# Input of the next group loaded into the columns of h during the dense stage, token pieces placed by a slot's room on VectorE, and exponentials placed apart from their readers

## What was changed

1. The input of a group is loaded into rows 0 to 12 of h, not into xg: for group g + 1 in the last stage of group g, quad 0 in the slot of i = 16 once the first 32 matmuls of fc1 are through (they are the last readers of quad 0's columns), quad 1 at i = 24 after all 64. Each load is split into four by columns. The last group leaves it out. The first group's load waits for the constants that h holds at first.
2. The table of pieces is made anew: the gathers' sums go by a slot's time as before, all other pieces by the room that a slot has on VectorE (0.2 to 3.5). The mix steps have six slots, not three. Order within the chains of a tile is kept.
3. The weights' exponential and its normalization, and the attention's exponentials with what follows, get new places; the distance from `expa` to `pT0` goes from 0.02 to 0.04 of a tile.

```diff
--- before.py
+++ after.py
@@ -53,7 +53,7 @@
 CHUNK_MODES = 12
 PIECE = CHUNK_MODES * 64
 
-MODE_SLOTS = {"f3": (2, 5), "mix": (1, 3, 5), "ts": (5,), "hi": (2, 5), "t3": (3, 7)}
+MODE_SLOTS = {"f3": (2, 5), "mix": (0, 1, 2, 3, 4, 5), "ts": (5,), "hi": (2, 5), "t3": (3, 7)}
 STEP_SLOTS = STEPS + LAG_W
 LAST_SLOTS = STEPS + LAG_T2 + 3
 
@@ -149,12 +149,14 @@
         sp.dma_start(cst[:, :], d["consts"]).then_inc(s_const, 16)
         sp.dma_start(h[:, 0:544], d["setup"]).then_inc(s_const, 16)
         sp.dma_start(ffn.cst, d["consts2"]).then_inc(ffn.s_const, 16)
-        sp.wait_ge(s_init, 2)
 
         def load_x(g, q):
 
-            sp.dma_start(xg[32 * q:32 * q + 12, 0:PX], d["x"][bass.ds(g * 24 + q * 12, 12), :]).then_inc(s_x[q], 16)
-            sp.dma_start(xg[32 * q + 12:32 * q + 13, 0:PX], d["ones"]).then_inc(s_x[q], 16)
+            for u in range(4):
+                at = slice(u * (PX // 4), (u + 1) * (PX // 4))
+                sp.dma_start(h[0:12, q * PX + u * (PX // 4):q * PX + (u + 1) * (PX // 4)],
+                             d["x"][bass.ds(g * 24 + q * 12, 12), at]).then_inc(s_x[q], 16)
+            sp.dma_start(h[12:13, q * PX:(q + 1) * PX], d["ones"]).then_inc(s_x[q], 16)
 
         def layer_norm(g, st):
 
@@ -193,16 +195,10 @@
                     src = o3[row:row + 1, (n % 2) * BANK:(n % 2 + 1) * BANK]
                     sp.dma_start(dst, src.rearrange("p (j x) -> p j x", x=P)).then_inc(s_out[n % 2], 16)
 
-        def tower(g, slots):
+        def tower(g, slots, ahead=True):
             slot = ffn.slots(sp, ffn.sp_event, g, slots)
             for st in range(LAYERS):
                 layer_norm(g, st)
-                if st == 0:
-                    for q in range(QUADS):
-                        if not isinstance(g, int) or g > 0:
-                            sp.wait_ge(s_y, g * (STAGES * STEPS))
-                            sp.nop(nofuse=True)
-                        load_x(g, q)
                 for i in range(STEP_SLOTS):
                     if i == LAG_T1 + 1:
                         conv_bias(g, st)
@@ -212,22 +208,32 @@
                 for name in MODE_SLOTS:
                     for n in MODE_SLOTS[name]:
                         if name == "mix":
-                            for k in (n - 1, n):
-                                if k < 3:
-                                    mixed(g, st, k)
-                                    piece(st, k + 3)
+                            k = n * 6 // N_MIX
+                            if k < 3:
+                                mixed(g, st, k)
+                                piece(st, k + 3)
                         slot()
             layer_norm(g, LAYERS)
             for i in range(LAST_SLOTS):
                 n = i - LAG_T2
                 if 3 <= n < STEPS + 3 and n % 2 == 1:
                     store_rows(g, (n - 3) // 2)
+                if n % 8 == 1 and n > 8 and ahead:
+                    q = n // 8 - 1
+                    sp.wait_ge(s_fc1, g * (PAIRS * 8) + 32 * (q + 1))
+                    sp.nop(nofuse=True)
+                    load_x(g + 1, q)
                 slot()
 
+        sp.wait_ge(s_prepc, 2)
+        sp.wait_ge(s_init, 3)
+        for q in range(QUADS):
+            load_x(0, q)
         tower(0, ORDER_0)
         tower(1, ORDER_1)
-        with sp.Fori(2, GROUPS) as g:
+        with sp.Fori(2, GROUPS - 1) as g:
             tower(g, ORDER_G)
+        tower(GROUPS - 1, ORDER_G, ahead=False)
         ffn.tail(sp, ffn.sp_event)
 
 
@@ -244,8 +250,7 @@
         pe.wait_ge(s_const, 32)
         for l in range(4):
             mm(bank(0)[:, l * P:(l + 1) * P], convT[:, l * P:(l + 1) * P], cbd, start=True, stop=True)
-        mm(bank(1)[0:32, 0:P], fc0T, cbd, start=True, stop=True)
-        mm(bank(1)[32:64, 0:P], fc0T, cbd, start=True, stop=True).then_inc(s_prep, 1)
+        mm(bank(1)[0:32, 0:P], fc0T, cbd, start=True, stop=True).then_inc(s_prep, 1)
         pe.wait_ge(s_prepc, 2)
         pe.wait_ge(ffn.s_const, 16)
 
@@ -266,11 +271,10 @@
                     pe.wait_ge(s_sq, sg + i - 1)
                 y = y_bank[0 if kind == "last" else i % 2]
                 if kind == "first":
-                    rows = slice(32 * q, 32 * q + 32)
                     if r == 0:
-                        pe.wait_ge(s_x[q], g * 32 + 32)
-                    for j, blk in enumerate(pixels(xg, 0, r)):
-                        last = mm(y[:, j * P:(j + 1) * P], blk[rows], wx[rows, :], start=True, stop=True)
+                        pe.wait_ge(s_x[q], g * 80 + 80)
+                    for j, blk in enumerate(pixels(h, q, i)):
+                        last = mm(y[:, j * P:(j + 1) * P], blk[0:32], wx[0:32, :], start=True, stop=True)
                 else:
                     if r == 0:
                         pe.wait_ge(s_aD, ab - A_FWD + A_T3 + 2 * (q + 1))
@@ -599,11 +603,12 @@
     @block.vector
     def _(dve):
         V = nc.vector
-        V.memset(xg[:, :], 0.0).then_inc(s_init, 1)
+        V.memset(h[0:32, 544:QUADS * PX], 0.0).then_inc(s_init, 1)
         V.memset(wx[:, :], 0.0).then_inc(s_init, 1)
         dve.wait_ge(s_init, 2)
         dve.wait_ge(s_prep, 1)
-        V.tensor_copy(wx[0:64, :], bank(1)[0:64, 0:P]).then_inc(s_prepc, 1)
+        V.tensor_copy(wx[0:32, :], bank(1)[0:32, 0:P]).then_inc(s_prepc, 1)
+        V.memset(h[0:32, 0:544], 0.0).then_inc(s_init, 1)
         dve.wait_ge(ffn.s_const, 16)
 
         def stage(kind, g, st, slot):
@@ -862,8 +867,8 @@
        + ["pick%d%s" % (n, x) for n in range(3) for x in ("eq", "mul", "sum")])
 JOBS = ["hT", "qkv", "att", "ctx", "res1", "h1T", "qpk", "sim0", "sim1",
         "h1Tq", "qT", "kT", "s0", "s1", "pT0", "o0", "pT1", "o1", "oT", "res2"]
-POST = [("h1Tq", 1.0), ("qT", 1.1), ("kT", 1.35), ("s0", 1.45), ("s1", 1.55), ("expa", 2.1), ("pT0", 2.12),
-        ("o0", 2.15), ("pT1", 2.18), ("o1", 2.21), ("oT", 2.25), ("res2", 2.3), ("ln2", 2.33), ("store", 2.45)]
+POST = [("h1Tq", 1.0), ("qT", 1.1), ("kT", 1.35), ("s0", 1.45), ("s1", 1.55), ("expa", 1.83), ("pT0", 1.87),
+        ("o0", 1.9), ("pT1", 1.93), ("o1", 1.96), ("oT", 2.0), ("res2", 2.05), ("ln2", 2.08), ("store", 2.2)]
 LINKS = {"ln1": 11, "best": 2, "index": 1, "sub": 1, "norm": 2, "o0": 1, "o1": 1, "ln2": 11}
 
 
@@ -879,7 +884,7 @@
     start, end = (-0.15, 0.08) if first else (-0.85, 0.08)
     events = [(start - 0.03, "hin")]
     events += [(start + (end - start) * n / len(PRE), kind) for n, kind in enumerate(PRE)]
-    events += [(0.1, "expw"), (0.11, "norm")]
+    events += [(0.02, "expw"), (0.06, "norm")] if first else [(-0.17, "expw"), (-0.12, "norm")]
     for u in range(HEADS):
         for p in range(PARTS):
             events.append((0.13 + (u + (p + 1) / PARTS) / HEADS, "scale%d%d" % (u, p)))
@@ -891,25 +896,52 @@
 EVENTS = sorted((e for tile in range(GROUPS * TILES) for e in tile_events(tile)), key=lambda e: e[0])
 
 
-def slot_times():
-
-    steps = [3.5] * STEPS + [2.5] * LAG_W
-    modes = [5.0] * sum(len(x) for x in MODE_SLOTS.values())
-    last = [3.0] * LAG_T2 + [5.6] * (STEPS - LAG_T2) + [3.5] * (LAG_T2 + 3)
-    return (steps + modes) * LAYERS + last
+def slot_ends(per_step, per_drain, rsqrt, modes, last):
+
+
+    steps = [rsqrt if i % 4 == 3 else per_step for i in range(STEPS)] + [per_drain] * LAG_W
+    modes = [modes[name] for name in MODE_SLOTS for _ in MODE_SLOTS[name]]
+    final = [last[0]] * LAG_T2 + [last[1]] * (STEPS - LAG_T2) + [last[2]] * (LAG_T2 + 3)
+    ends = np.cumsum((steps + modes) * LAYERS + final)
+    return [round(x) for x in ends / ends[-1] * TILES * UNIT]
+
+
+TIME = slot_ends(3.5, 2.5, 3.5, {"f3": 3.0, "mix": 4.0, "ts": 5.0, "hi": 4.0, "t3": 4.0}, (3.0, 5.6, 3.5))
+ROOM = slot_ends(1.0, 2.0, 0.2, {"f3": 0.7, "mix": 3.5, "ts": 0.5, "hi": 0.7, "t3": 0.7}, (1.0, 1.5, 2.0))
+SLOTS = len(TIME)
+
+
+def timetable():
+
+
+    table, ready = [], {}
+    for at, kind, tile in EVENTS:
+        sums = kind[0:4] in ("fold", "scal") or kind[0:3] == "sum"
+        g, part = divmod(at, TILES * UNIT)
+        ends = TIME if sums else ROOM
+        s = min(g, GROUPS) * SLOTS + (next(n for n, end in enumerate(ends) if part < end) if g < GROUPS else 0)
+        chain = (tile, "sums" if sums else "post" if kind in AFTER else "pre")
+        if kind == "kT":
+            s = max(s, ready[tile, "sums"])
+        if sums:
+            s = max(s, ready[tile, "pre"])
+        s = max(s, ready.get(chain, 0))
+        ready[chain] = s
+        table.append((s, at, kind, tile))
+    return sorted(table, key=lambda e: (e[0], e[1]))
+
+
+AFTER = [kind for kind, _ in POST]
+TABLE = timetable()
 
 
 def slot_order(g):
 
 
-    times = slot_times()
-    ends = [round(x) for x in np.cumsum(times) / np.sum(times) * TILES * UNIT]
-    slots, jobs, count = [[] for _ in times], 0, 0
-    for at, kind, tile in EVENTS:
-        at -= TILES * g * UNIT
-        if 0 <= at < TILES * UNIT or (g == GROUPS and at >= 0):
-            s = next((n for n, end in enumerate(ends) if at < end), len(ends) - 1)
```

(5 more changed lines are left out.)

## What the kernel has to compute

```python
h = layer_norm(x @ fc0_w + fc0_b)
for i in range(4):
    x1 = irfft2(modes 12x24 of rfft2(h) mixed by w1[i], w2[i])   # 32x32 complex per mode
    h = layer_norm(x1 + einsum(h, conv_w[i]) + conv_b[i])
    if i < 3: h = gelu(h)
h = gelu(h @ fc1_w + fc1_b); h = gelu(h @ fc2_w + fc2_b); h = h @ fc3_w + fc3_b
h = _layernorm(h + attn(h))                      # relu(q k^T) causal, rows / count, @ v, @ Wo
# memory layer: top 16 of 64 keys on each side, top 16 of their sums, softmax of the scores,
# k, v = weighted sums of 16 gathered rows of 64 per head (8 heads), then causal softmax attention
h = _layernorm(h + ffn(h))
```

## The kernel as it stood

| | us |
|---|---|
| median of 3 runs (7183.36 to 7193.13) | 7188.04 |
| the profiled execution | 7203.6 |
| its span | 7201.7 |

### Profiler output for the unedited kernel

One profiled execution on the slowest core, in us unless ns is written; L12 is line 12 of the kernel. 1 busy time (PEld: TensorE's weight loads), 2 busy tenths in 40 slices (PEclk: granted clock), 3 DMA queues, 4 the chain that ended last, 5 costly groups with the idle time before them and its releaser, 6 DMA issues.

```text
span 7201.7 us, 169674 instructions
## 1 busy us (share of the span) xinstructions
PE 4954.2 (69%) x62188; PEld 3883.9 (54%) x62188; DVE 4194.6 (58%) x14117; ACT 3650.3 (51%) x8988; POOL 4079.4 (57%) x4100
## 2 busy tenths in 40 slices
PE   8787777777776777767777777767778677771111
PEld 7764666366664666456663666636665566631111
DVE  4346666666665665566665656666665656654431
ACT  4345544645565555645446445565556454572322
POOL 0002666656665665746666466656666466666775
PEclk9897877868886787867778687877888677785555
DMA  1001222111221111112121111211121122211111
GB/s 38 22 15 27 60 64 58 45 51 56 59 58 46 55 56 55 54 41 58 56 62 45 49 56 55 60 47 56 56 58 54 42 58 58 62 43 45 51 52 41
DMA packets 181053, 364.88 MB, mean 51 GB/s; under 512 B 87424, under 2 KB 89472, under 8 KB 179840
## 3 DMA queue, kind: packets, MB, share of 16 engines
q0 software_dynamic: 131072, 268.70, 13.5%
q1 hardware_dynamic: 49104, 84.75, 3.9%
HBM read 351.06 MB, written 2.10 MB: 49 GB/s over the span
## 4 chain that ended last, share of the span: by engine, by line
PE 37%; DVE 21%; issue 18%; POOL 12%; ACT 8%; DMA 2%; SPq 1%; DVEq 1%; ACTq 0%; POOLq 0%
POOL ffn L1048 12%; PE psum L422 8%; PE psum L310 4%; PE psum L294 2%; PE psum L405 2%; PE psum L342 2%; DVE ffn L1205 2%; PE psum L281 2%; DVE ffn L1308 2%; DVE pl L657 2%; PE psum L282 2%; PE psum L273 2%; ACT ffn L1158 2%; PE psum L434 2%; DVE yz L649 2%
## 5 line engine op out<-in xcount | busy, mean ns | idle before, releaser
L1048 POOL DMA_INDIRECT ffn<-in_kv,ffn x4096 | 4079.2, 996 | 3077.2 <-issue 1878.9
L1158 ACT ACTIVATE ffn<-ffn 128x128 f32<-128x128 f32 x4096 | 1296.0, 392 | 620.7 <-DMA ffn<-in_kv,ffn 620.0
L422 PE MATMUL psum<-xg,wm 32*32 32x16 f32 x36864 | 568.3, 207 | 458.8 <-issue 424.2
L422 PEld LDWEIGHTS psum<-xg,wm 32*32 32x32 f32 x36864 | 530.1, 145 | 502.1 <-issue 495.1
L618 DVE TENSOR_REDUCE ssq<-sq 128x16 f32<-128x512 f32 x640 | 437.2, 684 | 495.3 <-ACT yz L494 446.4
L281 PEld LDWEIGHTS psum<-wconv,h 128*128 128x128 f32 x4096 | 556.9, 208 | 286.4 <-ACT yz L494 200.4
L491 ACT ACTIVATE sq<-psum 128x512 f32<-128x512 f32 x640 | 379.6, 593 | 629.9 <-PE psum L282 229.0
L281 PE MATMUL psum<-wconv,h 128*128 128x128 f32 x4096 | 614.0, 297 | 121.2 <-ACT yz L494 120.8
L294 PE MATMUL psum<-cst,yz 128*128 128x128 f32 x2560 | 455.2, 306 | 290.2 <-DVE yz L649 231.1
L294 PEld LDWEIGHTS psum<-cst,yz 128*128 128x128 f32 x2560 | 320.7, 155 | 596.7 <-DVE yz L649 336.0
L310 PE MATMUL psum<-cst,pl 128*128 128x96 f32 x4096 | 617.7, 303 | 19.2 <-DVE pl L657 18.5
(11 more groups left out here) (146 smaller groups left out, 8618.1 us busy)
## 6 DMA issues: line engine op xcount, KB each, us to landing
wm<-in_modes SPq DMA_DIRECT2D x192, 384.0 KB
ffn<-in_kv,ffn POOLq DMA_INDIRECT x4096
tower<-pl SPq DMA_DIRECT2D x512, 2.0 KB
xg<-in_x SPq DMA_DIRECT2D x16, 192.0 KB
ffn<-in_consts SPq DMA_DIRECT2D x1, 1497.0 KB, 11.6
ffn<-tower SPq DMA_DIRECT2D x32, 32.0 KB
out<-ffn SPq DMA_DIRECT2D x32, 32.0 KB
cst<-in_consts SPq DMA_DIRECT2D x1, 786.0 KB, 4.4
```

Of the source, the lines that this page charges most:

```text
L422: last = mm(out[rows, m * 16:(m + 1) * 16], wm[rows, w0 + ri * 32:w0 + (ri + 1) * 32], xs[rows, x0 + 16 * ri:x0 + 16 * ri + 16], start=(ri ...
L1048: self.nc.gpsimd.indirect_dma_start(out=self.gb[:, at:at + 128], out_offset=None, in_=self.d["kv"], in_offset=bass.IndirectOffsetOnAxis(ap ...
L1158: last = A(row, row, ACT.Identity, scale=self.wt[:, n * TOPK + k:n * TOPK + k + 1])
```

## Timing with the edit

New time over old: 0.9624, so faster.

| | us |
|---|---|
| before, median of 4 runs (7183.36 to 7202.90) | 7190.59 |
| after, median of 4 runs (6915.82 to 6924.54) | 6923.09 |
| ratio, 95% interval | 0.9624 (0.9608 to 0.9641) |
| span of the profiled execution, before / after | 7201.7 / 6920.2 |

A forecast was written before the change was run, and what follows sets the result against it. TensorE, held by short waits in a strictly ordered program, was taken to set the tower's pace. 145 + 25 - 10 + 90 + 80 - 30 + 17 = 317 us off gave 6871; predicted 6870 us, between 6700 and 7040.

The forecast's parts named there:

- Early load: At seven group starts TensorE waits 156.2 us for the input; loading it earlier was to take away 145 us.
- The stretch that the forecast showed for a start: 20 us of a group's start in the profile before, at a granted clock of 0.50, cited for the clock gain.
- Clock at the group's start: Group starts run at a granted clock of 0.50; without the input's hole about 25 us over all groups come back.
- First load: At the kernel's beginning, the first group's load starts later, behind the constants: 10 us lost.
- Exponentials: Moved places hide 90 of 136.3 us that transposes wait behind them; in the tail, going ahead of the last gather saves 17.
- Table: Token pieces move from step slots into the mix stage's idle time: 80 us won, 30 us lost inside the mixing.
- The 80 us: Part of 227.0 us of waits on VectorE's scaled rows, removed by moving token pieces out of step slots.
- The 30 us lost in the mode stages: Three more slots inside the mixing stop TensorE for chains of token matmuls: 30 us lost.
- The way to a slower kernel: Dependent token pieces sharing 192 mix slots make engines wait 2.5 us each: 480 us lost, 7320 us; slower given 0.04.

## Looking back

### Why the prediction was right in its sum and wrong in its terms

The forecast was 6870 us, within 6700 to 7040, and faster; measured were 6923.09 us. That the sum was near is luck: of the 160 us forecast for the early load nothing came, and the table alone gave 104 us more than its 50.

The main cause of the gain is the new table of pieces. Alone it takes the kernel from 7203 to 7048 us (ratio 0.9787, 0.9762 to 0.9813). The new places of the exponentials give 72 us alone (0.9899). Together, with the old loading of the input, the kernel takes 6933 us (0.9634, 0.9617 to 0.9650): the whole gain, as the full change has 0.9624. The product of the two single ratios is 0.9688, so some 40 us come only from the two together (10 to 70 by the three intervals); how they help each other was not tested.

- **Early load, forecast 145 + 25 - 10 = 160 us: this step failed.** The load alone measured 7208.6 against 7203.1 us (ratio 1.0005, 0.9985 to 1.0025), and taking it out of the full change costs at most a few tens of microseconds (0.9634 against 0.9624). The argument took a wait's total in the list, 156.2 us "for the input", as time that would come back. In its place the traces show three things. First, of TensorE's 23.91 us at one start, 7.7 us pass before VectorE has copied the last fc3, for which both TensorE and the issue of the load wait; with the input early, 11.53 us stay at another start, 7.78 of them for that copy and 3.75 with nothing named. So 12 us a start, not 20 or more, were the load's to give. Second, VectorE works through the next tile's maxima, indices and picks in these microseconds, and TensorE needs it again soon: with the early load alone there is a new wait of 5.82 us 14 us behind that start, and one that had been 10.40 us is 12.99 us, with VectorE busy 19.00 of 20 us. The stages last became 69 us shorter and the first stages' steps 74 us longer. The stretch that the forecast showed for a start had the sign of it: it begins 10 us after the input's arrival, and has TensorE busy for 7.09 and VectorE for 18.94 of 20 us. Third, in the full change one wait takes back most of the gain: see the exponentials below. With VectorE's chain cut to one head of eight in the first tile of seven groups (work is left out, and the output differs), the same load gave 69 us (7070.5 to 7001.3), 11 to 12 us at each of the six starts that the cut reaches. This shows that the chain hid most of its gain.
- **Clock at the group's start, forecast 25 us: failed with it.** The stretches behind the start still have a granted clock of 0.50, that is 1.2 GHz, with TensorE busy 7.16 and 10.79 us of 20 in the full change. The mean clock from 600 us to the end of the groups did rise, 0.78 to 0.80, and TensorE's busy time fell from 4954.2 to 4876.8 us at the same matmuls; but over the whole span the kernel with the new load alone has a mean of 0.762 against 0.764 before, and the full change has 0.771 with the new load or the old, so the rise belongs to the other parts.
- **First load, forecast 10 us lost: too much.** The first input matmul starts at 15.88 us, where it started at 14.91.
- **Exponentials, forecast 90 + 17 us: right kind, too large.** Alone they gave 72 us. The 136.3 us of waits are gone from the list, but others grew: with these places alone, TensorE's wait for ScalarE's copies (L321) rose from 25.0 to 78.4 us, and the last stages became 94 us longer. The term was also not separate from the table's: with the new table alone and the exponentials at their old places, the 136.3 us are 39.8. A second price appears beside the early load: ScalarE's exponential of the weights of a group's first tile, at 0.02, comes up before its input is ready, waited 11.12 us for VectorE at one start and held the tower's steps behind it. TensorE's matmuls on the input wait 86.4 us for ScalarE in seven places in the changed kernel, 5.2 us with the new places alone and 11.7 us in the changed kernel with the old load. Against that old load, 86 us of waiting before the first input matmul went (103.0 to 17.4), and 75 us came back in this row: this is where the full change gives back the early load's gain. A later place of this exponential beside the early load was not tried. In the tail, 13.4 us were saved behind the last gather, near the 17; the whole tail gained 11.
- **Table, forecast 80 - 30 = 50 us: right direction, 154 us measured alone.** The 80 us were for the steps, priced by the wait for VectorE's scaled rows (227.0 us, and 158.2 after the full change), and were near: with the new table alone the steps of the first four stages became 95 us shorter, though that wait fell only from 227.0 to 180.4 us. The 30 us lost in the mode stages failed in sign: these became 70 us shorter together, the mix 124 us longer and f3, ts, hi and t3 193 us shorter. The forecast left out that pieces in these short stages hold TensorE; that they did is read from the lengths and not tested by itself. The last stages took 23 us more. Of the 154 us, 105 remain with the six mix slots and the new times but without the weights by room. So slots and times together mattered more than the weights; the two were not tested apart.
- **The way to a slower kernel**, 2.5 us lost in each of 192 mix slots, 480 us in all, did not come: the mix stages grew by 36 us in the full change (1096.0 to 1131.6).

The changed kernel's ScalarE exponential in the trace (start, us, line, idle before):

```profile
4605.66 1.28 ACT L1195 ACT_TABLE_LOAD   x1
4618.06 0.31 ACT L1195 ACTIVATE ffn<-ffn 128x128 f32<-128x128 f32 x1 [11.12 <-DVE ffn L1300]
4618.28 1.26 ACT L1190 ACTIVATE ffn<-ffn 128x128 f32<-128x128 f32 x4
4619.45 0.57 ACT L495 ACTIVATE sq<-psum 128x512 f32<-128x512 f32 x1
```

The square of the tower's row (L495) is the fourth line: it needed nothing of the exponential, and came behind it because the engine's program has it there. The Trainium skill, in "Perfetto Trace Analysis", section "Optimization Strategies", says to optimize the engines that block the critical path when matmuls idle. The list of waits named a DMA as that blocker; taking it away alone changed nothing here, while cutting VectorE's work there and at the start of the tail gave 114 us with the DMA still late. So the rule holds only once the blocker is found by what is busy in the hole, not by the wait's name.

Part of the table's gain seems given back: in the full change the transposes wait 231.9 us for ScalarE's copies of h (57.5 before, 192.9 with the new table alone), and ScalarE waits 821.6 us for gathers (620.0 before, 695.9 with the new table alone). That the sums' pieces now come ahead of their gathers is argued from these lines, not tested.

### What to carry to other kernels

Before a wait is priced as a gain, look at which other engine is busy during it and what of that work the waiting engine needs next: if that engine is near full there, removing the wait only moves it. When small pieces of a side task are woven into a main loop, count where they stand as well as how much they weigh: here more insertion points in a long stage with slack, with slot times to match, brought more than the weights did. A piece placed apart from its reader must still stand behind its own input, or the wait moves to the writer's engine.

### What the runs showed of the hardware

A switch of ScalarE's table was cheaper than one might plan for. In the trace of the kernel after, the end of an ordinary activation, the load, and the first exponential follow each other (start, us):

```profile
4545.84 0.69 ACT L527 ACTIVATE cw<-psum,cst 128x512 f32<-128x512 f32 x1
4546.54 1.28 ACT L1199 ACT_TABLE_LOAD   x1
4547.83 0.40 ACT L1199 ACTIVATE ffn<-ffn 128x128 f32<-128x128 f32 x1
```

From the end of one activation (4546.53) to the start of the next it is 1.30 us. The Trainium skill, "ScalarE: Activation LUTs", section "What ACT_TABLE_LOAD costs", gives 1283 ns for the load, which the trace agrees with, and 1380 ns more for a drain, 2.66 us in all; here the measured 1.30 us decides, and no such drain shows between these instructions.
